# Prior counts of the sorting units read from PSUM by VectorE instead of through ScalarE's copy

**Profile.** One profiled execution on the slowest core, in us unless ns is written; L12 is line 12 of the kernel. 1 busy time (PEld: TensorE's weight loads), 2 busy tenths in 40 slices (PEclk: granted clock), 3 DMA queues, 4 the chain that ended last, 5 costly groups with the idle time before them and its releaser, 6 DMA issues.

```text
span 6808.1 us, 117280 instructions
## 1 busy us (share of the span) xinstructions
PE 4811.7 (71%) x29174; PEld 3508.9 (52%) x29174; DVE 4544.0 (67%) x14141; ACT 3302.1 (49%) x10964; POOL 4625.4 (68%) x3991
## 2 busy tenths in 40 slices
PE   3777677777666656777787467778885777777774
PEld 2555555555555535544432354444575666666663
DVE  7788888888766564444556644555556888888884
ACT  1444444444444436555554322222235777777771
POOL 3677777777777617777771377777505888888880
PEclk9878878778888756788896578888757788888785
DMA  1422222222222112232220223322113444444443
GB/s 44 129 50 50 49 49 49 50 49 49 48 48 47 40 31 63 62 63 62 61 59 23 74 63 64 66 62 61 43 30 51 53 51 53 51 51 51 53 48 115
DMA packets 415473, 376.95 MB, mean 55 GB/s; under 512 B 216186, under 2 KB 319878, under 8 KB 414700
## 3 DMA queue, kind: packets, MB, share of 16 engines
q0 software_dynamic: 215616, 129.75, 17.2%
q1 hardware_dynamic: 195408, 240.44, 11.0%
q10 hardware_dynamic: 3926, 0.89, 0.1%
HBM read 307.43 MB, written 63.33 MB: 54 GB/s over the span
## 4 chain that ended last, share of the span: by engine, by line
DMA 28%; PE 23%; POOL 21%; issue 16%; DVE 7%; ACT 2%; DVEq 1%; SPq 1%; POOLq 0%; ACTq 0%
POOL gath L860 16%; DMA gath<-table,idx 16%; DMA acc<-aggT,to_idx 10%; PE ps L2217 7%; POOL acc L920 5%; PE ps L2291 2%; PE ps L2306 2%; PE ps L2309 2%; DMA aggT<-acc_cells 1%; DMA table<-work 1%; PE ps L2171 1%; PE ps L2203 1%; PE ps L2458 1%; PE ps L2457 1%; PE ps L2188 1%
## 5 line engine op out<-in xcount | busy, mean ns | idle before, releaser
L860 POOL DMA_INDIRECT gath<-table,idx x3156 | 3284.9, 1041 | 1188.3 <-issue 1104.4
L920 POOL DMA_INDIRECT acc<-aggT,to_idx x796 | 1246.3, 1566 | 517.5 <-ACT aggT L1221 289.4
L2217 PE MATMUL ps<-onehot,gath 128*64 128x128 f32 x3184 | 545.1, 327 | 505.2 <-DMA gath<-table,idx 504.3
L1755 DVE TENSOR_SCALAR work<-iota_w,hT 128x32 bf16<-128x32 f16 (+11 forms) x2400 | 578.3, 302 | 294.3 <-PE ps L2309 291.5
L2217 PEld LDWEIGHTS ps<-onehot,gath 128*64 128x64 f32 x3184 | 438.5, 166 | 563.6 <-DMA gath<-table,idx 560.1
L2217 PE MATMUL ps<-onehot,hT 128*64 128x128 f32 x3128 | 526.8, 324 | 250.2 <-DVE hT L1648 212.6
L1156 ACT ACTIVATE cells_h<-ps 128x384 bf16<-128x384 f32 x1200 | 559.4, 480 | 289.0 <-PE ps L2291 286.8
L1621 DVE TENSOR_TENSOR onehot<-iota_f,dst_rel 128x512 f32<-128x512 f32 x988 | 673.1, 681 | 0.0
L1743 DVE TENSOR_SCALAR hT<-hT,part_no 125x1280 bf16<-125x1280 f16 x240 | 139.6, 582 | 777.2 <-PE ps L2291 551.4
L2217 PEld LDWEIGHTS ps<-onehot,hT 128*64 128x64 f32 x3128 | 426.2, 166 | 351.1 <-DVE hT L1648 271.4
L1063 ACT ACTIVATE idx<-src_f 128x4 int32<-128x4 f32 (+1 forms) x789 | 158.4, 201 | 915.6 <-DMA gath<-table,idx 910.1
(11 more groups left out here) (326 smaller groups left out, 11147.7 us busy)
## 6 DMA issues: line engine op xcount, KB each, us to landing
hT<-cell_rows SPq DMA_DIRECT2D x240, 312.5 KB
gath<-table,idx POOLq DMA_INDIRECT x3156, 2.6
hT<-in_edge_attr SPq DMA_DIRECT2D x390, 128.0 KB
aggT<-cell_dst SPq DMA_DIRECT2D x100, 384.0 KB
acc<-zeros SPq DMA_DIRECT2D x104, 125.0 KB
acc<-aggT,to_idx POOLq DMA_INDIRECT x796, 3.2
table<-work SPq DMA_DIRECT2D x100, 125.0 KB
aggT<-acc SPq DMA_DIRECT2D x100, 125.0 KB
```

What stands on the lines that cost most here:

```text
L860: nc.gpsimd.indirect_dma_start(out=gath[g.slot][:, j * D:(j + 1) * D], out_offset=None, in_=table[L][:, :], in_offset=bass.IndirectOffsetO ...
L920: nc.gpsimd.indirect_dma_start(out=acc[j][:, :], out_offset=bass.IndirectOffsetOnAxis(ap=to_idx[g.slot][:, j:j + 1], axis=0), in_=total[g. ...
L1755: ins = V.tensor_scalar(dst_cell[q % RING][:, e * WMAX:e * WMAX + w], iota_w[:, 0:w], dst_slot[:, c:c + 1], None, ALU.is_equal)
L2217: ins = T.matmul(to, rows[:, j * D:(j + 1) * D], onehot[slot][:, j * WINDOW:(j + 1) * WINDOW], start=(j == 0), stop=(j == TILES - 1))
```

**Old kernel.**

| | before |
|---|---|
| median of 3 runs | 6806.51 us (6802.82 to 6809.55) |
| profiled execution, its own time | 6810.0 us |
| span of the profiled execution | 6808.1 us, 117280 instructions |
| PE busy | 4811.7 us (71%) |
| PE weight load busy | 3508.9 us (52%) |
| VectorE (DVE) busy | 4544.0 us (67%) |
| ScalarE (ACT) busy | 3302.1 us (49%) |
| GpSimd (POOL) busy | 4625.4 us (68%) |
| granted TensorE clock, mean | 0.788 |

**Computes.**

```python
h = jnp.maximum(_layernorm(x, axis=-1), 0.0)
x = x + _L0_gnn_ref(h, edge_attr_64, src, dst, ...)

def _L0_gnn_ref(node_feats, edge_feats, src, dst, We1, be1, We2, be2, Wn, bn, Wc, bc, Wo, bo):
    f = ssp(edge_feats @ We1 + be1)          # ssp(x) = softplus(x) - log 2
    f = ssp(f @ We2 + be2)
    h = node_feats @ Wn + bn
    msg = h[src] * f
    agg = jax.ops.segment_sum(msg, dst, num_segments=node_feats.shape[0])
    out = ssp(agg @ Wc + bc)
    return out @ Wo + bo
```

**Change tried.** VectorE's multiplication takes the prior counts (128 x 100, float32) straight from their PSUM bank instead of the float16 copy in SBUF. ScalarE's copy, its SBUF area and its semaphore go. TensorE may write the bank again only once VectorE has read it, so both of its waits are now for `s_pick`, and `count_through` is issued in phase 2 of the unit instead of phase 1.

```diff
-        prior = sort_area(2224, 50)
...
-        s_pcopy = sem("prior_counts_copied")
...
-            def copy_prior(u):
-                act.wait_ge(s_prior, u.n + 1)
-                wait_for(act, s_pick, u.n)
-                act.activation(prior, ps_prior, ACT.Copy).then_inc(s_pcopy, 1)
-
...
             def sorting_steps(at):
-                if at.t % SLOTS == 1 and at.unit():
-                    copy_prior(at.unit())
                 filter_steps(at)
...
             def sort_pick(u):
-                dve.wait_ge(s_pcopy, u.n + 1)
-                V.tensor_tensor(picked, prior.rearrange("p (x b o) -> p x b o", x=1, o=1).to_broadcast([P, SORT_TILES // 2, BLOCKS, 2]),
+                dve.wait_ge(s_prior, u.n + 1)
+                V.tensor_tensor(picked, ps_prior.rearrange("p (x b o) -> p x b o", x=1, o=1).to_broadcast([P, SORT_TILES // 2, BLOCKS, 2]),
                                 at_block[u.slot], ALU.mult).then_inc(s_pick, 1)
...
             def count_before(u):
 
                 pe.wait_ge(s_blk, 3 * u.n + 3)
-                wait_for(pe, s_pcopy, u.n)
+                wait_for(pe, s_pick, u.n)
...
             def count_through(u):
 
-                pe.wait_ge(s_pcopy, u.n + 1)
+                pe.wait_ge(s_pick, u.n + 1)
...
                     if u and at.t >= 0:
                         if phase == 0:
                             count_before(u)
-                        if phase == 1:
+                        if phase == 2:
                             count_through(u)
```

**After the run.** New time over old: 0.9947, so faster.

| | before | after |
|---|---|---|
| median of 5 runs | 6806.51 us (6802.82 to 6818.86) | 6772.26 us (6769.34 to 6778.87) |
| span of the profiled execution | 6808.1 us | 6774.0 us |
| ratio after / before | | 0.9947, 95% interval 0.9935 to 0.9958 |

What follows compares the result with a forecast made beforehand. GpSimd's gather issues were taken to bound the first layer's sorting steps. Held issues gave 19 us; with some given back, net 17 us off 6806.5, so 6789 us, range 6768 to 6808.

Steps and rivals of the forecast that it cites:

- What bounds the stage: First layer's sorting steps: GpSimd sets the pace, busy 1322.3 us issuing gathers from 300 to 2000 us; other engines have slack.
- the idle time that the prediction gave to waiting for ScalarE's indices: GpSimd, 300 to 2000 us: 25.0 of 379.8 us idle waits for ScalarE's indices; 354.1 is its own pause between issues.
- The main cause: GpSimd's gather issues: one begun inside VectorE's multiplication of two SBUF inputs took 1.53 us, 0.59 more than undisturbed.
- The evidence for PSUM being harmless: GpSimd's issue at 1524.68 us still takes 0.94 us while VectorE runs an operation with one PSUM input at 1524.70.
- VectorE's own time: VectorE's multiplication of 800 elements, 982 ns from SBUF: about 1.0 us again from PSUM, no saving.
- the slope behind it: VectorE's multiplication: 1.05 ns an element, between 413 ns for 256 elements with a PSUM input and 982 ns for 800.
- ScalarE and TensorE off the path: ScalarE's 96 copies of 0.234 us, 22 us in all, are off the path; two small TensorE matmuls move one step later.
- The size of the loss: GpSimd's issues held by the multiplication: 0.2 us a unit after scaling, 19 us; net 17 us off.
- The chance: GpSimd's issues, one every 1.36 us, fall into the multiplication's 0.98 us with a chance of 0.7.
- The loss of one: A gather issue that begins inside the multiplication loses up to 0.86 us, on average 0.4.
- The scaling: Held issues: 0.28 us a unit cut to 0.2, as the reckoning over all such operations gave about 2.0 against 1.45.
- Given back: GpSimd's shifted issues meet the neighbouring VectorE operations, which returns some of the 19 us and leaves 17 net.

**Why the prediction was right in direction and too small in size.**

**What bounds the stage: right.** The prediction said that GpSimd, issuing one gather after the other, sets the pace in the 288 steps that sort. Over them 1137 issues took 1200.1 us before and 1162.2 after, with 346.6 us between them in both, so the whole change of the stage, 37.9 us, lies in how long GpSimd's issues last. One reading beside it was wrong: the idle time that the prediction gave to waiting for ScalarE's indices was the usual pause of 0.30 us, as no pause in the sorting steps is longer than 0.32 us.

**The main cause: right.** The prediction said that the change would act through GpSimd: an issue takes 0.94 us undisturbed, but one that begins while VectorE multiplies two SBUF tensors is held up, about until the multiplication ends. Measured: before, 87 issues began inside one of the 96 multiplications and averaged 1.387 us, 38.9 us above 0.94 in all; with the counts read from PSUM 78 begin inside it and average 0.942 us, 0.2 us in all. Each held issue ended 0.81 to 0.83 us after the multiplication, not with it. That difference of 38.7 us, against a stage that is 37.9 us shorter and a kernel that is 34.25 us faster, is the main cause. That it is the place of the operand and not its kind was shown by a run: with ScalarE's copy made float32 but kept in SBUF, so that VectorE read the same kinds of number as after the change, the kernel took 6809.0 us, nothing gained, and issues inside the multiplication still averaged 1.370 us. The other things that the change altered were ruled out by the runs told below, with the copies put back and with TensorE's order changed alone.

**The evidence for PSUM being harmless: weaker than it was read.** The prediction took it from one issue of 0.94 us, at 1524.68 us, beside an operation with a PSUM input at 1524.70. That issue began first, and an issue that begins first loses nothing to two SBUF inputs either; the timeline before has

```profile
1515.37 0.95 POOL L860 DMA_INDIRECT gath<-table,idx  x1 [0.30 <-issue]
1515.50 1.04 DVE L1551 TENSOR_TENSOR work<-hT,cells_h 128x800 f16<-128x800 f16 x2
```

So the step came true on a row that couldn't tell. The same trace could: 185 issues of the sorting steps began inside one of the three filter operations with a PSUM input (lines 1637, 1642 and 1654) with no other operation running, 141 of them at least 0.045 us behind its start and with more than 0.2 us of it left; the longest of all took 0.96 us.

The Trainium skill, "SBUF — State Buffer", section "Who interferes with whom", states that a VectorE instruction with two SBUF inputs contends with a GpSimd instruction that reads SBUF, as its second input comes through a read interface that the two share, while one with at most one SBUF input and outside the two-port modes doesn't. The traces agree: 1.387 us against 0.942. The same section infers that descriptor generation is not held up by such an operation; here issues of indirect gathers, which take their offsets from the SBUF tile `idx`, were, by 0.45 us on average, and the measurement decides. Which part of an issue waits, the reading of offsets or the writing of descriptors, no run here shows.

**VectorE's own time: right.** The prediction had about 1.0 us for the multiplication from PSUM and no saving. It took 983 ns against 982. But the slope behind it had the multiplication itself as one of its two points, so at 800 elements it could only give back the 982 ns that went in; that PSUM costs no more there was assumed, and came true.

**ScalarE and TensorE off the path: right.** The prediction gave no value to the 96 copies of 0.234 us nor to the later counts. With the copies put back into the changed kernel, and VectorE waiting for them, it took 6771.51 us, the whole gain kept. With the two small matmuls moved one step later and nothing else changed, the kernel before took 6811.68 us, a ratio of 1.0 (0.9991 to 1.001).

**The size of the loss: too small by half.** The time lies within the stated range, near its lower end, but the gain, 34.25 us, is twice the 17 that were forecast. The prediction put 0.2 us a unit on the held issues, 19 us in all and 17 after something given back; it measured 38.9 / 96 = 0.41 us a unit. Three parts of the term failed:

- The chance. It took the issues to begin anywhere, one every 1.36 us, so that 0.7 of the multiplications would meet one. 87 of 96 did, 0.91. The steps aren't free to drift: ahead of 71 of the 96 multiplications VectorE had waited 0.7 us or more before it multiplied with the gathered rows. The first issue after a multiplication's start began 0.22 to 0.28 us behind it in 49 units, 0.60 us in 39 and 1.20 us in 8, and nowhere else. That the waiting fixes these distances is a reading of the trace; no run tested it alone.
- The loss of one. It took 0.4 us on average, for a start at any point inside the multiplication. An issue inside it ended 0.81 to 0.83 us after the multiplication did, in every such case of the kernel before, so it loses what is left of the multiplication less 0.12 us. Over half of the starts lay 0.22 to 0.28 us after the multiplication's own, which costs about 0.6 us, and the rest 0.60 us after it, which costs about 0.26; the average was 0.447 us.
- The scaling. The product, 0.28 us, was cut to 0.2 because the same reckoning over all such operations of a unit gave 2.0 us where the average issue showed 1.45. The 2.0 comes out only when the two or three operations in a row of lines 1547 and 1551 are taken for one long operation each. The trace doesn't: of 149 held issues that began in them, 145 ended 0.81 to 0.83 us after the one operation in which they began. Taken one by one, the reckoning gives 1.33 us a unit, and 129.9 / 96 = 1.35 was measured in the sorting steps. So nothing called for the cut, and without it the sum would have been 27 us. Random places were a fair guess for all operations together and a poor one for this one, where the trace says 0.41 and not 0.28.

**Given back: smaller than thought.** About 2 us were expected to return through neighbouring operations. What all other operations cost GpSimd was 91.0 us before and 91.8 after, 0.8 us. That so little came back is luck: issues begun in the products with the gathered rows cost 4.7 us less and those in the slot one-hots 8.8 us more, over all operations such moves happened nearly to cancel, and nothing in the prediction could tell how they would.

What stays open: why the places fall as they do. When the multiplication, still from SBUF, was moved behind two operations of the same phase, its own cost fell to 16.0 us, but that of all others rose by 42.6 us, and the kernel took 6830.02 us (ratio 1.0032). Sums over the trace tell this afterwards; nothing here foretold it.

**What to carry to other kernels.**

Where GpSimd's indirect DMAs set the pace, sort their durations by the VectorE operation that was running when each began: the floor (0.94 us here) and what stands above it under each operation is the price of that operation, and it can be larger than any busy time that the operation saves. Take an operand of the costliest one from PSUM if it is there anyway, and check that the operation takes no longer for it; a copy to SBUF made for it by an engine with time to spare can still cost time on GpSimd. Don't reckon the price of one operation with random places, and don't move an operation without expecting the others to meet the gathers elsewhere.

**What the runs showed of the hardware.**

- An issue of an indirect gather (128 rows, 940 ns at the least) that began inside a multiplication of two SBUF tensors ended 0.81 to 0.83 us after it, in all 88 cases before the change (87 and one inside the last multiplication) and all 86 with the float32 copy. Its cost is what is left of VectorE's operation, so one long operation is worse than its share of time: 0.98 of the 16.1 us of a unit, 6%, made 38.9 of the 129.9 us, 30%.
- Who begins first decides, and sharply. In the sorting steps before the change 459 issues began inside a VectorE TENSOR_TENSOR operation with two SBUF inputs that had more than 0.2 us left and ran alone. The 57 that began within 0.043 us of its start lost nothing, the 402 that began 0.045 us or more after it were all held. After the change 18, begun up to 0.044 us behind the start, lost nothing, and 294, from 0.046 us on, were held.
- The same multiplication of 800 elements took 982 ns from float16 in SBUF, 982 from float32 in SBUF and 983 from float32 in PSUM. The broadcast float16 input gave it no speed that the others lacked, while an equally long product of two float16 tensors (line 1551) took 563 ns.
